# Three bank pairs for row products, a read-out bias folded into its matrix, and a new order of evictions in a transformer layer

## What was changed

- PSUM: the two 2 KB buffers PT and PU become one tensor, and their four KB together a third pair of banks, PC. Row products of stages A and B go round PA, PB, PC.
- Stage A: ScalarE runs the sigmoid of a tile ahead of the two scalings (`norm0`, `norm1`), and the scales of the next block behind all eight relus and squares. Small constants load from another queue, and the loads of later blocks wait for the first weight.
- Stage M: the bias of the read-out is added as a row to each slice of `m_s`, on VectorE. The pass `yb` of stage B goes.
- Stage B: the bias `b2` is no longer a one-row matmul ahead of each half of `w2` but an addition on VectorE (`s_bias`). All eight squares are on VectorE. The mix of `f` writes into a third buffer of the ring BT, so that all of `mix_k` runs in one piece ahead of the last tile's `t3`. On ScalarE the second relu of `k` stands behind the second pair of scales.

```diff
-        PT = PS("PT", [128, 1024], BF16)
-        PU = PS("PU", [128, 1024], BF16)
+        PTU = PS("PTU", [128, 2048], BF16)
         WX = (PW, PX)
         AB = (PA, PB)
-        PUf = PU.bitcast(F32)
-        TT = (PT, PU)
+        PC = PTU.bitcast(F32)
+        ABC = (PA, PB, PC)
+        PT = PTU[:, 0:1024]
+        PUf = PC[:, 512:1024]
...
+        BT = (bt0, bt1, bt2)
...
+            def r(m, j):
+
+                g = 4 * m + j
+                pe.wait_ge(S.a_xr, 8 * (m + 1))
+                pe.wait_ge(S.wr_in, 16)
+                pe.wait_ge(S.a_x1m, g - 1)
+                for h in range(2):
+                    for ck in range(NCT):
+                        i = pe.e.matmul(ABC[2 * g % 3][:, 512 * h:512 * (h + 1)],
+                                        XR[m % 2][:, 512 * ck + 128 * j:512 * ck + 128 * (j + 1)],
+                                        wr_s[:, C * ck + 512 * h:C * ck + 512 * (h + 1)],
+                                        start=(ck == 0), stop=(ck == NCT - 1))
+                i.then_inc(S.a_rmm, 1)
+
+            def v(m, j):
+                g = 4 * m + j
+                pe.wait_ge(S.wv_in, 16)
+                pe.wait_ge(S.a_kact, 8 * (m + 1))
+                pe.wait_ge(S.a_sig, g)
+                for h in range(2):
+                    for dk in range(NCT):
+                        i = pe.e.matmul(ABC[(2 * g + 1) % 3][:, 512 * h:512 * (h + 1)],
+                                        kactT[:, 512 * dk + 128 * j:512 * dk + 128 * (j + 1)],
+                                        wv_s[:, C * dk + 512 * h:C * dk + 512 * (h + 1)],
+                                        start=(dk == 0), stop=(dk == NCT - 1))
+                i.then_inc(S.a_vmm, 1)
...
+                    r(m, j)
+                    v(m, j)
+                    for i in range(4):
+                        if j == 1 and FOLD_AT[i] == m:
+                            fold(i, m)
...
                 else:
-                    for dk in range(4):
-                        relu_sq(m, dk)
                     scales(m + 2)
-                    for dk in range(4, NCT):
-                        relu_sq(m, dk)
                     for j in range(4):
+                        sig(j)
                         if m + 2 < NM:
                             norm0(m + 2, j)
                         norm1(m - 1, j)
-                        sig(j)
             return scales, norm1
...
+            a.e.dma_start(out=ident_b[:, :], in_=IDENT_B[:, :]).then_inc(S.cst_in, 16)
+            for n in EARLY:
+                a.e.dma_start(out=cc[n][:, :], in_=COL[n][:, :]).then_inc(S.cst_in, 16)
...
+            q.wait_ge(S.wk_in, 16)
             load_x(1)
+            load_xa(0)
+            for j in range(4):
+                tr_ln(1, j)
...
+                v.e.scalar_tensor_tensor(out=rbc[:, 512 * h:512 * (h + 1)], in0=WX[h][:, :], scalar=-1.0 / (C * SHIFT),
                                          in1=outb_f[:, 512 * h:512 * (h + 1)], op0=ALU.mult, op1=ALU.add
                                          ).then_inc(S.m_ybev, 1)
-            v.e.tensor_copy(b2_bc[:, :], b2_f[:, :]).then_inc(S.m_ybev, 1)
-            v.e.tensor_scalar(out=ndg_c[:, :], in0=dng_c[:, :], scalar1=-1.0, scalar2=None, op0=ALU.mult
-                              ).then_inc(S.m_qb, 1)
+            v.wait_ge(S.m_ybev, 2)
+            for cb in range(NCT):
+                v.wait_ge(S.m_mm, cb + 1)
+                v.e.scalar_tensor_tensor(out=m_s[:, C * cb:C * (cb + 1)], in0=AB[cb % 2][:, :], scalar=ndg_c[:, cb:cb + 1],
+                                         in1=rbc[:, :], op0=ALU.mult, op1=ALU.add).then_inc(S.m_ev, 1)
...
+        def r_bank(f, j):
+            return (16 * (f + 1) + (4, 10, 12, 14)[j]) % 3
+
+        def v_bank(f, j):
+            return (16 * (f + 1) + (5, 11, 13, 15)[j]) % 3
...
             def y(a, j):
                 pe.wait_ge(AT_IN[a % 2], 16 * (NM // 2 + a // 2 + 1))
+                if j < 3:
+                    pe.wait_ge(S.b_x2, 4 * (a - 1) + j + 2)
                 if j == 0:
+                    pe.wait_ge(S.b_t3, 4 * (a - 2) + 3)
+                elif j == 1:
                     pe.wait_ge(S.b_sig, 4 * (a - 1))
-                    pe.wait_ge(S.b_x2, 4 * a - 1)
-                elif j == 1:
+                elif j == 2:
                     pe.wait_ge(S.b_t3, 4 * (a - 1))
-                    pe.wait_ge(S.b_x2, 4 * a)
                 else:
-                    pe.wait_ge(S.b_a1, 4 * a + j - 1)
-                row_mm(AB[j % 2], BT[a % 2], j, m_s).then_inc(S.b_ymm, 1)
+                    pe.wait_ge(S.b_a1, 4 * a + 1)
+                row_mm(ABC[(16 * a + j) % 3], BT[a % 3], j, m_s).then_inc(S.b_ymm, 1)
...
             def r(f, j):
                 g = 4 * f + j
                 pe.wait_ge(S.wr2_in, 16)
                 pe.wait_ge(S.b_xr, 8 * (f + 1))
-                if f + 1 < NM and j == 0:
-                    pe.wait_ge(S.b_a1, 4 * (f + 1) + 3)
-                if f + 1 < NM and j == 1:
-                    pe.wait_ge(S.b_x2, 4 * (f + 1) + 3)
-                pe.wait_ge(S.b_sig, g)
-                row_mm(PA, xrT2, j, wr2_s).then_inc(S.b_rmm, 1)
+                if j == 0:
+                    pe.wait_ge(S.b_a1, min(4 * (f + 1) + 2, NT))
+                    pe.wait_ge(S.b_t3, 4 * f)
+                elif j == 1:
+                    pe.wait_ge(S.b_x2, min(4 * (f + 1) + 2, NT))
+                    pe.wait_ge(S.b_sig, g)
+                elif j == 2:
+                    pe.wait_ge(S.b_x2, min(4 * (f + 1) + 4, NT))
+                else:
+                    pe.wait_ge(S.b_t3, 4 * f + 2)
+                row_mm(ABC[r_bank(f, j)], BT[f % 3], j, wr2_s).then_inc(S.b_rmm, 1)
 
             def v(f, j):
                 g = 4 * f + j
                 pe.wait_ge(S.wv2_in, 16)
-                pe.wait_ge(S.b_kact, 4 * (f + 1))
-                pe.wait_ge(S.b_kact1, 4 * (f + 1))
-                if f + 1 < NM and j == 0:
-                    pe.wait_ge(S.b_a1, 4 * (f + 1) + 4)
-                if f + 1 < NM and j == 1:
-                    pe.wait_ge(S.b_x2, 4 * (f + 1) + 4)
-                pe.wait_ge(S.b_t3, g)
-                row_mm(PB, kact2, j, wv2_s).then_inc(S.b_vmm, 1)
+                pe.wait_ge(S.b_kact, 8 * (f + 1))
+                if j == 0:
+                    pe.wait_ge(S.b_a1, min(4 * (f + 1) + 3, NT))
+                elif j == 1:
+                    pe.wait_ge(S.b_x2, min(4 * (f + 1) + 3, NT))
+                    pe.wait_ge(S.b_t3, 4 * f + 1)
+                elif j == 2:
+                    pe.wait_ge(S.b_sig, 4 * f + 2)
+                else:
+                    pe.wait_ge(S.b_sig, 4 * f + 3)
+                row_mm(ABC[v_bank(f, j)], kact2, j, wv2_s).then_inc(S.b_vmm, 1)
...
             def w2(a, j):
                 pe.wait_ge(S.w2_in, 16)
                 pe.wait_ge(S.b_h, 8 * (a + 1))
                 if j == 0:
-                    pe.wait_ge(S.b_a1, 4 * a + 3)
-                    if a >= 1:
-                        pe.wait_ge(S.b_sig, 4 * (a - 1) + 1)
+                    pe.wait_ge(S.b_a1, 4 * (a + 1))
                 elif j == 1:
-                    pe.wait_ge(S.b_a1, 4 * (a + 1))
-                    if a >= 1:
-                        pe.wait_ge(S.b_t3, 4 * (a - 1) + 1)
+                    pe.wait_ge(S.b_sig, 4 * (a - 1) + 1)
+                elif j == 2:
+                    pe.wait_ge(S.b_t3, 4 * (a - 1) + 1)
                 else:
-                    pe.wait_ge(S.b_x2, 4 * a + j - 1)
-                bank = AB[j % 2]
-                for h in range(2):
-                    pe.e.matmul(bank[:, 512 * h:512 * (h + 1)], ones_b[0:1, :], b2_bc[0:1, 512 * h:512 * (h + 1)],
-                                start=True, stop=False)
-                    for ck in range(NCT):
-                        i = pe.e.matmul(bank[:, 512 * h:512 * (h + 1)], xkh[:, 512 * ck + 128 * j:512 * ck + 128 * (j + 1)],
-                                        w2_s[:, C * ck + 512 * h:C * ck + 512 * (h + 1)],
-                                        start=False, stop=(ck == NCT - 1))
-                i.then_inc(S.b_mmm, 1)
+                    pe.wait_ge(S.b_x2, 4 * a + 1)
+                row_mm(ABC[(16 * a + 6 + j) % 3], xkh, j, w2_s).then_inc(S.b_mmm, 1)
...
         def dve_b(v):
-            def yb(a, j):
+            def a1_add(a, j):
 
                 g = 4 * a + j
                 v.wait_ge(X1_IN[j], 16 * (a + 2))
                 v.wait_ge(S.b_a1n, g - 2)
                 v.wait_ge(S.b_s, g - 2)
+                v.wait_ge(S.b_ymm, g + 1)
                 v.e.scalar_tensor_tensor(out=a1b[:, C * (g % 3):C * (g % 3 + 1)], in0=x1i[:, C * (g % 8):C * (g % 8 + 1)],
-                                         scalar=rs1[:, g:g + 1], in1=yb_bc[:, :], op0=ALU.mult, op1=ALU.add
-                                         ).then_inc(S.b_a0, 1)
-
-            def a1_add(a, j):
-                g = 4 * a + j
-                t = a1b[:, C * (g % 3):C * (g % 3 + 1)]
-                v.wait_ge(S.b_ymm, g + 1)
```

(146 more changed lines are left out.)

108 lines of the change are left out of this document (37 added, 71 removed).

## The program it belongs to

```python
def ffn(x):                      # first and last sub-layer, each as x + 0.5 * ffn(norm(x))
    x_prev = shift_by_one_token(x)
    xr = mu_r * x + (1 - mu_r) * x_prev
    xk = mu_k * x + (1 - mu_k) * x_prev
    r = sigmoid(xr @ W_r.T)
    return r * (square(relu(xk @ W_k.T)) @ W_v.T)

def attn(x):                     # middle sub-layer, as n + ... , n = norm(x)
    n = x + delta(layernorm(x))  # delta rule; read-out y = (q summed over k, u) @ out_w + out_b
    return n + relu(layernorm(n) @ w1 + b1) @ w2 + b2

x = x + 0.5 * ffn(norm(x))
x = x + attn(norm(x))
x = x + 0.5 * ffn(norm(x))
```

## The kernel as it stood

| what | value |
|---|---|
| median of 3 runs | 3746.74 us (3740.8 to 3752.54) |
| the profiled execution: its own time | 3751.14 us |
| its span | 3749.5 us |
| TensorE matmul busy | 3348.1 us (89%) |
| VectorE busy | 2099.6 us (56%) |
| ScalarE busy | 1343.3 us (36%) |
| GpSimd busy | 254.6 us (7%) |
| granted TensorE clock, 500 to 800 us (stage A) | 0.89 |
| granted TensorE clock, 2800 to 3200 us (stage B) | 0.99 |

### One profiled run, no edit

One profiled execution on the slowest core, in us unless ns is written; L12 is line 12 of the kernel. 1 busy time (PEld: TensorE's weight loads), 2 busy tenths in 40 slices (PEclk: granted clock), 3 DMA queues, 4 the chain that ended last, 5 costly groups with the idle time before them and its releaser, 6 DMA issues.

```text
span 3749.5 us, 46770 instructions; the slowest of 8 cores (3725.4 to 3749.5 us)
## 1 busy us (share of the span) xinstructions
PE 3348.1 (89%) x16594; PEld 1504.4 (40%) x16594; DVE 2099.6 (56%) x2915; ACT 1343.3 (36%) x1769; POOL 254.6 (7%) x140
## 2 busy tenths in 40 slices
PE   4697898898999999999998969899999999999997
PEld 1243343344444444444444423333333333333333
DVE  4777777663445445445444255555555565655554
ACT  3355455444333333333332123333333333333332
POOL 2307226000000000000000000000000000000000
PEclk9899999889999999999999979999999999999999
DMA  9567677636111211211216632322332222333321
GB/s 213 153 181 214 180 206 222 152 110 171 34 46 35 57 46 35 57 46 34 57 34 112 129 68 74 75 67 73 79 72 70 75 72 69 77 79 79 79 68 51
DMA packets 480740, 351.55 MB, mean 94 GB/s; under 512 B 405376, under 2 KB 405376, under 8 KB 480512
## 3 DMA queue, kind: packets, MB, share of 16 engines
q1 hardware_dynamic: 462928, 306.57, 32.4%
q0 software_dynamic: 16288, 41.95, 5.3%
q10 hardware_dynamic: 1296, 0.04, 0.0%
HBM read 181.78 MB, written 88.08 MB: 72 GB/s over the span
## 4 chain that ended last, share of the span: by engine, by line
PE 62%; DVE 18%; issue 11%; ACT 6%; DMA 2%; DVEq 0%; SPq 0%; ACTq 0%
PE PA L300 5%; PE PA L1407 5%; PE PB L309 5%; PE PX L1414 5%; PE PW L1414 4%; PE PB L1407 3%; PE PB L1488 3%; PE PA L1488 3%; PE PA L910 3%; PE PW L763 3%; PE PA L851 3%; PE PX L763 3%; PE PB L851 3%; DVE bnA L1546 3%; DVE xrT L381 2%
## 5 line engine op out<-in xcount | busy, mean ns | idle before, releaser
L300 PE MATMUL PA<-wr_s,xrT 128*128 128x512 bf16 x1024 | 257.1, 409 | 59.7 <-ACT r_sb L582 59.7
L309 PE MATMUL PB<-wv_s,kactT 128*128 128x512 bf16 x1024 | 246.3, 396 | 41.6 <-DVE x1b L420 32.2
L1407 PE MATMUL PA<-wr_s,xrT 128*128 128x512 bf16 x1024 | 241.5, 391 | 42.8 <-ACT r_sb L1741 38.3
L1618 DVE SCALAR_TENSOR_TENSOR r_sb<-PB,r_sb 128x1024 f32<-128x1024 f32 x64 | 78.3, 1223 | 350.5 <-PE PB L1407 293.1
L1407 PE MATMUL PB<-wv_s,kact 128*128 128x512 bf16 x1024 | 231.4, 379 | 0.0
L420 DVE SCALAR_TENSOR_TENSOR x1b<-PB,r_sb 128x1024 f32<-128x1024 f32 x64 | 78.3, 1224 | 213.4 <-PE PB L309 147.5
L300 PEld LDWEIGHTS PA<-wr_s,xrT 128*128 128x128 bf16 x1024 | 105.5, 104 | 202.6 <-issue 118.4
L309 PEld LDWEIGHTS PB<-wv_s,kactT 128*128 128x128 bf16 x1024 | 103.5, 101 | 174.4 <-issue 80.6
L1407 PEld LDWEIGHTS PA<-wr_s,xrT 128*128 128x128 bf16 x1024 | 101.6, 100 | 175.0 <-issue 64.1
L1157 ACT ACTIVATE S_b<-S_f 128x1024 bf16<-128x1024 f32 x120 | 126.8, 1057 | 120.4 <-DVE S_f L1049 111.5
L1407 PE MATMUL PA<-m_s,bt 128*128 128x512 bf16 x512 | 118.6, 386 | 47.2 <-DVE a1b L1534 45.6
(11 more groups left out here) (239 smaller groups left out, 6234.7 us busy)
## 6 DMA issues: line engine op xcount, KB each, us to landing
x0a<-X SPq DMA_DIRECT2D x64, 512.0 KB, 5.7
X1S<-x1b SPq DMA_DIRECT2D x64, 512.0 KB, 3.2
x1i<-X1S SPq DMA_DIRECT2D x64, 512.0 KB, 3.8
OUT<-x1i SPq DMA_DIRECT2D x64, 512.0 KB, 2.9
x0b<-X SPq DMA_DIRECT2D x15, 2048.0 KB, 12.7
A0N<-a0nb SPq DMA_DIRECT2D x64, 256.0 KB, 4.7
xtok<-A0N SPq DMA_DIRECT2D x16, 1024.0 KB, 5.8
pstg<-WG POOLq DMA_DIRECT2D x24, 512.0 KB, 5.5
```

The source lines that it names most:

```text
L300: i = pe.e.matmul(PA[:, 512 * h:512 * (h + 1)], xr[:, 512 * ck + 128 * j:512 * ck + 128 * (j + 1)], wr_s[:, C * ck + 512 * h:C * ck + 512 ...
L309: i = pe.e.matmul(PB[:, 512 * h:512 * (h + 1)], kactT[:, 512 * dk + 128 * j:512 * dk + 128 * (j + 1)], wv_s[:, C * dk + 512 * h:C * dk + 5 ...
L1407: i = pe.e.matmul(bank[:, 512 * h:512 * (h + 1)], lhs[:, 512 * ck + 128 * j:512 * ck + 128 * (j + 1)], rhs[:, C * ck + 512 * h:C * ck + 51 ...
```

## Timing with the edit

Run time went down by 5.5%.

The changed kernel takes 3537.36 us (median) against 3746.74 us: the ratio is 0.9446, 95% interval 0.943 to 0.9463, so some 209 us are gone, 5.5% by the ratio.

A forecast was written before the change was run, and what follows sets the result against it. TensorE's chain was taken to bound both halves, waiting for bank pairs to be read. Stage A 105 us, earlier start 5 and stage B 70 made 180 us, 3747 - 180 = 3567; put at 3570 us, between 3525 and 3630.

The forecast's parts named there:

- the start: Stage A: an earlier start of the kernel was to give some 5 us.
- the slow matmuls: Stage A: slow matmuls go along with the waits of r, and are the larger part.
- would nearly become the limit: Stage A: VectorE has about 38 us of work a block, stretched where GpSimd works, against 42 us on TensorE.
- waits of `r` for the sigmoid: Stage B: these waits, 10.4 us over four blocks or 2.6 a block, were to go.
- waits of `y`: Stage B: these waits, 7.7 us in one bank alone, mostly go, as VectorE loses yb and mixes in one piece.
- The term for the bias: Stage B: dropping eight bias matmuls a block, priced at 0.22 us each, was to give 1.7 us a block.
- The `k` term: Stage B: waits of k for the relu grow by about 3 us a block, second relu behind second scales.
- The other side: Stage B: VectorE becomes the chain, holding up k and w1 by 8 us a block, giving 3765 us; slower 0.03.

## Looking back

### Why the prediction was right, and where its terms were off

**The main cause.** TensorE sets the end in both feed-forward halves, and the change removed waits and instructions from its chain. Stage A became 80 us shorter (855.8 to 776.0), stage B 129 us (1594.9 to 1465.8), the rest 5 us. In stage A the wait of a row product for the first sigmoid went, and with it the matmuls at the lower clock behind it: with two bank pairs and the old place of the sigmoid put back together, stage A took 850.8 us. (These are times of the slowest core; by the median of the eight cores stage A went from 839.1 to 761.9 us, and back to 843.1.) In stage B three things went: 128 one-row bias matmuls (put back: 50 us more, 54 by the median of the cores), the sharing of two bank pairs (put back: 27, by the median 34) and a VectorE pass ahead of the statistics (a pass of the same shape put back: 64, by the median 68). These three make 141 us, more than the 129 gained. Two things fit that excess: the products `k` lose 3.1 us a block in the new order, and the parts are not independent (with the two pairs put back, 2.8 of the 4.1 us of idle time at `k` went away).

**The total was closer than its parts.** The forecast was 180 us and some 209 were measured, but stage A was forecast 27 us too high and stage B 59 us too low. That the two errors partly cancel is luck.

**Stage A: mechanism right, gain too high.** The forecast was 110 us, the start included: the sigmoid first and a third bank pair would end the wait, 50 us a block would become 43, and 15 blocks would gain 7 us each. Measured are 83 us with the 3 us of the start. A block fell from 50.7 to 44.6 us, over 14 blocks and not 15: on the slowest core the first two blocks together took 146 us before and 152 after, so nothing was gained there (six other cores took 141 to 143 us, a gain of about 4; why two cores took some 9 us longer stays open). The forecast also called the slow matmuls the larger part of the loss; measured before the change, they were 3.5 us a block on the slowest core, and 1.4 to 1.8 on six of the other cores, beside 5.2 to 6.0 us of idle time. Nor did the forecast see that either half of the edit is enough. By the median of the cores stage A took 780 us with two pairs but the sigmoid first, 781 with three pairs but the sigmoid last, 843 with neither, and 762 with both. Both edits give TensorE one more product to run ahead of the same late engine. Over blocks 2 to 15 of all cores TensorE stood idle 1.6 to 2.0 us a block with both edits, 2.3 to 3.6 with one of them, 5.7 to 6.3 with neither.

**The rest of stage A is VectorE beside GpSimd.** The forecast said that VectorE, stretched where GpSimd works, would nearly become the limit. In the changed kernel the remaining wait of blocks 2 to 15 is for VectorE's product, and only while GpSimd prepares weights: three blocks with GpSimd busy for 38 to 51 us wait 5.8 to 8.7 us, the other eleven at most 0.1 us. Windows of the changed kernel: from and to, length, busy time with count of TensorE, its weight loads, VectorE, ScalarE and GpSimd, granted clock, share of the DMA engines, GB/s.

```profile
281.45:334.04 52.59, 43.88 (x194) 19.25 (x193) 42.92 (x60) 26.67 (x36) 49.30 (x27) 0.90 0.84 243
467.84:509.28 41.44, 41.44 (x193) 18.78 (x192) 34.89 (x62) 26.73 (x36) 0.00 (x0) 1.00 0.82 224
688.00:812.00 124.00, 124.00 (x576) 56.17 (x574) 76.92 (x123) 70.82 (x96) 0.00 (x0) 1.00 0.63 173
```

The first window is one block with GpSimd busy 49.3 of 52.6 us: TensorE stands still for 8.7 us and its clock averages 0.90 of 2.4 GHz. The second is one block with GpSimd idle and nearly the same work on VectorE (62 instructions against 60), at nearly the same DMA share (0.82 and 0.84): VectorE is busy 34.9 us in place of 42.9, TensorE never stops, the clock is 1.00, and the block takes 41.4 us. The third is the last three blocks, where VectorE has less to do. Two VectorE instructions in the first window (groups by line), one that reads two tensors from SBUF (the on-chip memory) and one that reads one from there and one from PSUM:

```profile
L395 DVE SCALAR_TENSOR_TENSOR xrT<-dscr,mur_c,lnT 128x512 bf16<-128x512 bf16 x8 | 8.8, 1099 | 0.0
...
L434 DVE SCALAR_TENSOR_TENSOR x1b<-PB,r_sb 128x1024 f32<-128x1024 f32 x2 | 2.4, 1224 | 1.5 <-PE PB L312 1.4
```

and in the second:

```profile
L395 DVE SCALAR_TENSOR_TENSOR xrT<-dscr,mur_c,lnT 128x512 bf16<-128x512 bf16 x8 | 6.0, 746 | 0.0
...
L434 DVE SCALAR_TENSOR_TENSOR x1b<-PA,r_sb 128x1024 f32<-128x1024 f32 x2 | 2.4, 1224 | 1.1 <-PE PA L312 1.1
```

The first takes 1099 ns with GpSimd at work and 746 ns without; the second takes 1224 ns in both. That it is GpSimd and not the DMA transfers follows from the same trace, without an experiment: these two windows have nearly the same DMA share, and in the third, at 0.63, the mean is 742 ns. The Trainium skill (SBUF — State Buffer, section "SBUF: two separate sides") says that a VectorE instruction with two SBUF inputs and a GpSimd instruction that reads SBUF take turns on a shared pair of ports, the loser blocked for a whole instruction; the trace agrees, with 1099 against 746 ns for the instruction with two SBUF inputs.

**Stage B: every sign right, one term half its size and another missing.** The forecast was a net gain of 4.3 us a block: waits of `r` for the sigmoid 2.6, bias matmuls 1.7, waits of `y` some 3, less 3 for `k`. Measured are 7.9 us a block over the steady blocks. The term for the bias was half its size. A one-row matmul was priced like any pipelined one, 0.22 us; it costs 0.43, so eight of them cost 3.3 us a block, and this was in the timeline of the kernel before:

```profile
2869.91 0.39 PE L1485 MATMUL PA<-b_bc,ones_b 1*128 1x512 bf16 x1
2870.23 1.90 PE L1488 MATMUL PA<-w_s,xkh 128*128 128x512 bf16 x8
2872.06 0.39 PE L1485 MATMUL PA<-b_bc,ones_b 1*128 1x512 bf16 x1
2872.38 1.90 PE L1488 MATMUL PA<-w_s,xkh 128*128 128x512 bf16 x8
2874.21 0.39 PE L1485 MATMUL PB<-b_bc,ones_b 1*128 1x512 bf16 x1
```

A tile takes 4.30 us from its first one-row matmul to that of the next tile, where a tile without them takes 3.45. The mean of 384 ns in the group's row, read beside the 379 ns of every other matmul, hides this: both are lengths of overlapping instructions, and the price is the distance between starts. The Trainium skill (TensorE: Matmul & The Clock Gate, section "Why this matters for your kernels") says that a matmul over 32 rows takes as long as one over 128. Carried over to one row, of which the page does not speak, that gives an estimate of 0.22 us; here it cost 0.43, so the measurement decides.

Second, the forecast counted idle time alone. Slow matmuls behind the waits of `y`, `r` and `w1` went as well, 0.2 to 0.5 us a block in each, and so did 1.2 us of waits of `w1` for transposed tiles and relus; together 2.3 us a block that the sum did not have.

**The `k` term was right, and it is what the order still costs.** The forecast said that the waits of `k` would grow by about 3 us a block, since the second relu now stands behind the second pair of scales; idle time and slow matmuls together grew by 3.1 us. The timeline of the changed kernel shows the chain:

```profile
2955.85 1.28 ACT L1718 ACT_TABLE_LOAD   x1 [16.27 <-DVE mv L1571]
...
2960.53 0.57 ACT L1740 ACTIVATE r_sb<-PW 128x512 f32<-128x512 f32 x1
...
2961.24 1.89 PE L1434 MATMUL PW<-xkh,wk_s 128*128 128x512 bf16 x8 [2.12 <-ACT r_sb L1740]
...
2964.17 0.29 ACT L1718 ACTIVATE lgs<-mv,ccols 128x2 f32<-128x2 f32 x1 [3.07 <-DVE mv L1571]
...
2964.76 0.58 ACT L1740 ACTIVATE r_sb<-PX 128x512 f32<-128x512 f32 x1
...
2965.49 1.89 PE L1434 MATMUL PX<-xkh,wk_s 128*128 128x512 bf16 x8 [2.35 <-ACT r_sb L1740]
```

ScalarE stands idle for 3.07 us until VectorE's fourth statistics arrive, then computes the scales, then the relu; TensorE waits twice, 2.12 and 2.35 us. So VectorE's order between the last `v` and the fourth statistics is on the path, and that is where the dropped pass was worth most: with a pass of its shape put back, idle and slow time at `k` together grew from 5.7 to 9.1 us a block, which is 3.5 of the 4.4 us by which a block became longer. VectorE's new work elsewhere is not: taking the bias additions, 4.6 us a block, off VectorE again changed the idle time of `k` only from 4.09 to 3.88 us.

**The other side** did not come: the strongest case against the forecast was that VectorE would become the chain of stage B and cost 8 us a block. It is the chain only at `k`, for 3 us a block, and the waits it ended at `y` and `w1` were worth more.

Not tried: the second relu ahead of the second scales, the squares back on ScalarE, and the split mix. What each of these is worth stays open.

### What to carry to other kernels

Read the price of a matmul from the distance between starts in the timeline; its duration does not show what it costs in a stream. When two edits each give the same engine one more unit of slack ahead of the same late producer, do not add their gains, and test them by undoing both at once: undone singly they cost 18 and 19 us here, together 81, by the median of the eight cores. Read small effects on all cores: the slowest core alone gave 11 and 9. On an engine with much idle time, find out which stretch of its work another engine waits for: four passes put into such a stretch cost 4.4 of their 5.1 us a block, while four passes in another stretch (the bias additions) cost next to nothing: taking them out changed the idle time of `k` by 0.2 us a block.

### What the hardware showed that was not expected

- A matmul over a single row ahead of a chain of full ones cost 0.43 us, twice the distance between full ones (0.216 us): 0.32 us to the next start, and 0.10 us more in the eight matmuls behind it.
- With all eight cores running, TensorE ran three whole blocks of stage A without a gap at a granted clock of 1.00, that is 2.4 GHz (the last three, 124 us).
